# The first pass of a graph layer: MLP on pairs of node tiles, its steps spread over blocks, degree indicators eight tiles at a time

## What was changed

The MLP is taken on pairs of node tiles: its first product has 256 columns per matmul in place of 128, and its steps are spread over two blocks, so that a turned message is used in the block after the one that made it, and the second product in the block after the first. Attention has a bank of its own (`pM`), the MLP another (`pP`), and the transposed message takes the bank of the silu layers (`pH`) when these are through. The degree indicators are made with two VectorE instructions for eight tiles (a half block), one block ahead, in place of two per tile. Four bodies stand ahead of the loop, and after the last block four steps (`mix_tail`) finish the MLP.

The diff is cut to its core; of the functions of `Mix` only the new text is shown.

```diff
-        node, bin_ = sb("node", [P, 4, P], BF16), sb("bin", [P, 4, BINS], BF16)
+        node, bin_ = sb("node", [P, 2, G, P], BF16), sb("bin", [P, 2, G, BINS], BF16)
...
-        mix = Mix(k, c)
+        mix = Mix(k, c, pH)
+        FIRST = 4
...
-            body(0, 0, 0, 0, True)
-            with eng.Fori(0, (NB - 3) // 2) as i:
+            for b in range(FIRST):
+                body(b, b % 2, b // 2, False, dict(pair=b // 2 - 1, turn=b >= 1, mlp=b >= 2, done=False))
+            with eng.Fori(0, (NB - 3 - FIRST) // 2) as i:
                 for j in range(2):
-                    body(i * 2 + (j + 1), (j + 1) % 2, i + j, i + 1, False)
-            body(NB - 2, 1, (NB - 3) // 2, (NB - 1) // 2, False)
-            body(NB - 1, 0, (NB - 1) // 2, None, False)
+                    body(i * 2 + (j + FIRST), j, i + FIRST // 2, False, dict(pair=i + (FIRST // 2 - 1)))
+            for b in range(NB - 3, NB):
+                body(b, b % 2, b // 2, b == NB - 1, dict(pair=b // 2 - 1))
+
+        def mix_tail(eng, step):
+
+            for b in range(NB, NB + 4):
+                seq = dict(seq=min(b, NB + 1)) if step != mix.pe else {}
+                for d in range(DUOS):
+                    step(eng, b, b % 2, d, b // 2 - 1, attend=False, turn=b == NB, mlp=b < NB + 3, done=b % 2 == 0, **seq)
...
-                def codes(b, j, d):
-                    n = duo_of(b, d)
-                    dve.wait_ge(counted.sem, counted.of(n - 2))
-                    for u in range(2):
-                        g, s = 2 * d + u, (2 * d + u) % 4
-                        nc.vector.tensor_scalar(node[:, s, :], iota_b[:, :], keyb[:, j, g, 0:1], None, ALU.is_equal)
-                        m = nc.vector.tensor_scalar(bin_[:, s, :], iota_b[:, 0:BINS], keyb[:, j, g, 1:2], None, ALU.is_equal)
+                def codes(b, j, h):
+
+                    if not (isinstance(b, int) and b < 2):
+                        wait(dve, counted, duo_of(b - 2, 4 * h + 3))
+                    g = slice(h * G // 2, (h + 1) * G // 2)
+                    for to, wide, f in ((node, P, 0), (bin_, BINS, 1)):
+                        m = nc.vector.tensor_tensor(to[:, j, g, :], iota_b[:, 0:wide].unsqueeze(1).to_broadcast([P, G // 2, wide]),
+                                                    keyb[:, j, g, f:f + 1].to_broadcast([P, G // 2, wide]), ALU.is_equal)
                     m.then_inc(coded.sem, 1)
...
+                for h in range(2):
+                    codes(0, 0, h)
+
+                def body(b, j, own, last, mixing):
                     for d in range(DUOS):
-                        codes(b, j, d)
-                        if turn is not None and d == 3:
+                        if not last and d == 3:
                             mark(b + 1, 1 - j, own + j)
+                        if not last and d in (4, 6):
+                            codes(b + 1, 1 - j, d // 2 - 2)
                         if d == 5 and not (isinstance(b, int) and b + 2 >= NB):
                             wait(dve, attr_turned, b)
                             fetch_attr(b + 2, j)
-                        mix.dve(dve, b, j, d, first)
+                        mix.dve(dve, b, j, d, **mixing)
                 over_blocks(dve, body)
-                for d in range(DUOS):
-                    mix.dve(dve, NB, 1, d, last=True)
+                mix_tail(dve, mix.dve)
...
+                        pe.wait_ge(mix.turned_ready.sem, mix.turned_ready.of(b - 2))
...
-                    wait(pe, coded, duo_of(b, d))
-                    for s in (2 * d % 4, 2 * d % 4 + 1):
-                        m = nc.tensor.matmul(pD[:, 0:BINS], node[:, s, :], bin_[:, s, :], start=False, stop=True, skip_group_check=True)
+                    if d % 4 == 0:
+                        wait(pe, coded, b * 2 + d // 4)
+                    for g in (2 * d, 2 * d + 1):
+                        m = nc.tensor.matmul(pD[:, 0:BINS], node[:, j, g, :], bin_[:, j, g, :], start=False, stop=True, skip_group_check=True)
                     m.then_inc(counted.sem, 1)
 
-                def body(b, j, own, turn, first):
+                def body(b, j, own, last, mixing):
                     for d in range(DUOS):
-                        if turn is not None or d + AHEAD < DUOS:
+                        if not last or d + AHEAD < DUOS:
                             weights(*duo_ahead(b, j, d))
-                        if turn is not None and 1 <= d < 6:
+                        if not last and 1 <= d < 6:
                             prep(b + 1, 1 - j, d - 1)
                         degrees(b, j, d)
-                        mix.pe(pe, b, j, d, own, first)
+                        mix.pe(pe, b, j, d, pre=(up_silu, (b if last else b + 1) * 4 + 3), **mixing)
...
+        self.st, self.mv = sb("st", [P, 3, 6]), sb("mv", [P, 3, 2])
+        self.ve, self.sd, self.rs, self.nb = sb("ve", [P, 3]), sb("sd", [P, 3]), sb("rs", [P, 3]), sb("nb", [P, 3])
+        self.mlp = sb("mlp", [P, 2, D])
+        self.mn, self.mT, self.hid = sb("mn", [P, D]), sb("mT", [P, 2, 2, P]), sb("hid", [P, 4, 2 * P])
+        self.o1, self.o2 = sb("o1", [P, 2, D]), sb("o2", [P, 2, D])
+        self.pM = c.enter_context(nc.psum_tensor("m_pM", [P, 512], F32))
+        self.pP = c.enter_context(nc.psum_tensor("m_pP", [P, 512], F32))
+        self.pT = turn_bank
+        self.q_in, self.x_in = Signal(sem("q_in"), 16), Signal(sem("x_in"), 32)
+        s = lambda name, lead=LEAD: Signal(sem(name), lead=lead)
+        self.attended, self.projected, self.turned = s("attended"), s("projected"), s("turned")
+        self.hidden, self.mlp_out = s("hidden"), s("mlp_out")
...
+    def load_x(self, sp, pair, n, both):
+
+        sp.wait_ge(self.hidden.sem, self.hidden.of(pair * 2 - 1))
+        for h in range(2):
+            sp.dma_start(self.x[:, :, h, :], self.k.xtab[bass.ds(n + (h if both else 0), 1)].rearrange("a p (c v) -> p (a c) v", c=2))\
+                .then_inc(self.x_in.sem, 16)
...
+    def pe(self, pe, n, odd, d, pair, attend=True, turn=True, mlp=True, done=True, pre=None):
         nc, k, D = self.k.nc, self.k, self.k.D
+        def hidden(m_):
+            if m_ in (0, 2):
+                pe.wait_ge(self.hid_ready.sem, self.hid_ready.of(pair * 2 + m_ // 2 - 1))
+            at = (m_ % 2) * 2 * P
             for ch in range(4):
+                x = (self.x if ch < 2 else self.mT)[:, ch % 2].rearrange("p a b -> p (a b)")
+                m = nc.tensor.matmul(self.pP[:, at:at + 2 * P], self.w1[:, ch, m_ * P:(m_ + 1) * P], x, start=ch == 0, stop=ch == 3)
+            if m_ % 2:
+                m.then_inc(self.hidden.sem, 1)
+        if attend and d == 0:
+            wait(pe, self.q_in, n)
+            pe.wait_ge(self.normed.sem, self.normed.of(n - 1))
+            for w, at in ((k.KS, 0), (k.KV, D)):
+                for ch in range(2):
+                    m = nc.tensor.matmul(self.pM[:, at + ch * P:at + (ch + 1) * P], w[:, ch, :], self.q[:, ch * P:(ch + 1) * P],
+                                         start=True, stop=True)
+            m.then_inc(self.attended.sem, 1)
+        elif attend and d == 2:
             wait(pe, self.msg_T, n)
             for ch in range(2):
+                m = nc.tensor.matmul(self.pM[:, 0:D], self.msgT[:, ch, :], self.wm[:, ch, :], start=ch == 0, stop=ch == 1)
             m.then_inc(self.projected.sem, 1)
+        elif attend and d == 7:
             wait(pe, self.normed, n)
+            if pre is not None:
+                wait(pe, *pre)
             for ch in range(2):
+                m = nc.tensor.transpose(self.pT[:, ch * P:(ch + 1) * P], self.mn[:, ch * P:(ch + 1) * P], k.ident[:, :])
             m.then_inc(self.turned.sem, 1)
+        if not mlp:
+            return
+        if not odd and d in (1, 3, 5, 6):
+            if d == 1:
+                wait(pe, self.turned_ready, min(n - 1, k.NT - 1) if isinstance(n, int) else n - 1)
+                wait(pe, self.x_in, pair)
+                pe.wait_ge(self.mlp_kept.sem, self.mlp_kept.of(pair - 1))
+            hidden((1, 3, 5, 6).index(d))
+        elif odd and d in (1, 3):
+            h = d // 2
+            if h == 0:
+                wait(pe, self.hid_ready, pair * 2 + 1)
+            for ch in range(4):
+                m = nc.tensor.matmul(self.pP[:, h * D:(h + 1) * D], self.hid[:, ch, h * P:(h + 1) * P], self.w2[:, ch, :], start=ch == 0, stop=ch == 3)
+            if h == 1:
+                m.then_inc(self.mlp_out.sem, 1)
     def credit_dve(self, dve):
+        for s in (self.den_eps, self.den_inv, self.msg_T, self.stat, self.aggr, self.var_eps, self.rstd, self.shift,
+                  self.gained, self.acc_msg, self.acc_done):
+            s.credit(dve)
+    def dve(self, dve, n, odd, d, pair, attend=True, turn=True, mlp=True, done=True, seq=None):
         nc, k, D = self.k.nc, self.k, self.k.D
+        mlp = mlp and odd
+        seq = n if seq is None else seq
+        which = slice(0 if attend else 1, 3 if mlp else 1)
+        if attend and d == 0:
```

(152 more changed lines are left out.)

54 lines of the change are left out of this document (5 added, 49 removed).

## The computation

```python
h = silu(edge_attr @ fc_w1 * (1.0 / np.sqrt(8.0)))          # per edge
h = silu(h @ fc_w2 * (1.0 / np.sqrt(64.0)))
w = h @ fc_w3 * (1.0 / np.sqrt(64.0))
...
deg = segment_sum(ones(E), src, num_segments=N)
...
Z = 1.0 / (einsum('nlhd,nhd->nlh', Q, K.sum(axis=1)) + ATT_EPS)   # per node
msg = einsum('nlhd,nhdv,nlh->nlhv', Q, KV, Z) * L
msg = msg.reshape(N, L, C) @ Wm
msg = layernorm(msg, g1, b1)
h = concatenate([x, msg], axis=-1) @ W1
h = relu(h) @ W2
msg = layernorm(h, g2, b2)
return x + msg
```

## Where the time went without the edit

| what | value |
|---|---|
| time, median of 3 (lowest, highest) | 3691.01 us (3688.82, 3756.14) |
| the profiled execution | 3711.05 us, span 3709.3 us |
| whole span, busy | PE 79%, DVE 57%, ACT 53%, POOL 54% |
| 900 to 1400 us, busy of 500 us | PE 368.3, DVE 195.6, ACT 253.4, POOL 265.8 us; DMA share 0.25 |
| granted TensorE clock there, and in 1800 to 2900 us | 0.87, 0.97 |
| 700 to 1600 us: indicators, node (L847) and bin (L848) | 494 each, 275 ns and 260 ns |
| 700 to 1600 us: table loads of ScalarE (L1301, L779) | 31 each, 1283 ns |
| timeline at 1000 us: eight matmuls of 128x256 (L1217) | 1.99 us |
| timeline at 1020 us: gap between two scatters when the records are ready | 0.30 us |

### Profiler output for the unedited kernel

The page is one execution under the profiler, slowest core; times in us unless marked ns, Lnnn a source line. Parts: engine busy times, 40 slices in busy tenths (PEclk is TensorE's granted clock), DMA queues, the critical chain, the costliest instruction groups (busy, mean ns, idle before and its releaser), DMA issues. The chain is left out here.

```text
span 3709.3 us, 60117 instructions
## 1 busy us (share of the span) xinstructions
PE 2915.3 (79%) x12386; PEld 1781.7 (48%) x12387; DVE 2130.8 (57%) x6969; ACT 1965.0 (53%) x4779; POOL 2002.2 (54%) x1957
## 2 busy tenths in 40 slices
PE   1887777777777777777688889888888786599997
PEld 1775555555555554555333333333333385366665
DVE  4997333343333343333688888898888686232322
ACT  6443554445544455544577777777777524222222
POOL 4443555555555555555577777777777523432321
PEclk9998888888988898888899999999999875699998
DMA  6443222222222222222455656565565614212220
GB/s 180 154 152 120 95 89 89 90 89 89 90 90 86 92 90 89 89 90 84 150 193 189 201 192 203 194 197 191 190 202 195 131 50 152 72 58 91 74 82 8
DMA packets 232858, 460.11 MB, mean 124 GB/s; under 512 B 54374, under 2 KB 147450, under 8 KB 232552
## 3 DMA queue, kind: packets, MB, share of 16 engines
q0 software_dynamic: 88240, 239.90, 19.8%
q1 hardware_dynamic: 142966, 218.69, 18.1%
q10 hardware_dynamic: 1600, 0.92, 0.1%
HBM read 290.90 MB, written 175.17 MB: 126 GB/s over the span
## 5 line engine op out<-in xcount | busy, mean ns | idle before, releaser
L765 POOL DMA_INDIRECT rec<-e_rec,e_place x784 | 757.6, 966 | 675.2 <-ACT e_rec L801 517.0
L1129 PE MATMUL s_pO<-s_msg,s_eq 128*128 128x512 f32 x1664 | 911.1, 630 | 153.6 <-DVE s_msg L1100 131.1
L1006 POOL DMA_INDIRECT s_y<-ytab,s_w x832 | 883.0, 1061 | 265.3 <-issue 236.2
L1051 ACT COPY sums<-s_pO x832 | 482.5, 580 | 293.7 <-PE s_pO L1129 274.3
L800 ACT ACTIVATE e_rec<-e_pW,e_shb 128x128 f32<-128x128 f32 x784 | 245.2, 364 | 661.4 <-PE e_pW L906 652.8
L1129 PEld LDWEIGHTS s_pO<-s_msg,s_eq 128*128 128x128 f32 x1664 | 298.2, 195 | 553.3 <-issue 538.7
L1090 DVE TENSOR_TENSOR s_ev<-s_y,s_w 128x384 f32<-128x384 f32 x416 | 229.1, 551 | 165.9 <-DMA s_y<-ytab,s_w 147.3
L1125 PE MATMUL s_pO<-s_zero_b 128*128 128x512 bf16 x832 | 321.8, 387 | 0.0
L906 PE MATMUL e_pW<-e_fc,e_h 64*128 64x256 f32 x1568 | 299.7, 462 | 0.2 <-ACT e_rec L801 0.2
L1197 PE MATMUL m_pM<-m_x,w 128*128 128x128 f32 x784 | 191.4, 389 | 131.8 <-ACT m_mT L1315 78.3
L1032 ACT ACTIVATE s_eq<-iota,s_w 128x128 f32<-128x128 f32 x832 | 288.1, 396 | 11.6 <-DMA s_w<-rec 11.6
(11 more groups left out here) (308 smaller groups left out, 5252.4 us busy)
## 6 DMA issues: line engine op xcount, KB each, us to landing
s_w<-rec SPq DMA_DIRECT2D x208, 528.0 KB
s_y<-ytab,s_w POOLq DMA_INDIRECT x832
rec<-n_zer SPq DMA_DIRECT2D x99, 132.0 KB, 1.7
rec<-e_rec,e_place POOLq DMA_INDIRECT x784, 2.4
buf<-e_zeros SPq DMA_DIRECT2D x48, 172.0 KB, 2.1
x_w<-in_L_ffn_w SPq DMA_DIRECT2D x16, 512.0 KB, 5.3
x_w<-in_L_ffn_w SPq DMA_DIRECT2D x8, 1024.0 KB, 7.3
x_xb<-buf SPq DMA_DIRECT2D x8, 952.0 KB
```

Of the source, the lines that this page charges most:

```text
L765: pool.indirect_dma_start(k.rec, bass.IndirectOffsetOnAxis(ap=place[:, j, g:g + 1], axis=0), rec[:, j, g, :], None).then_inc(sent[j].sem, 16)
L1006: pool.indirect_dma_start(y[:, s_, :], None, k.ytab, bass.IndirectOffsetOnAxis(ap=w[:, c_, q, D + 1:D + 2].bitcast(I32), axis=0)).then_inc ...
L1051: nc.scalar.copy(k.sums[:, bass.ds(to, CNT)], pO[:, bass.ds(at, CNT)]).then_inc(kept.sem, 1)
L1129: nc.tensor.matmul(pO[:, bass.ds(at[q], CNT)], eq[:, m % 4, g % 2, :], msg[:, m % 4, g % 2, 0:8, :].rearrange("p a c -> p (a c)"), start=F ...
```

## Timing with the edit

Run time went down by 6.9%.

The changed kernel takes 3436.11 us (3428.24 to 3454.09, five runs) against 3693.61 us in the same measurement: a ratio of 0.931, 95% interval 0.9276 to 0.9344. It is faster, and the time lies inside the predicted range, 56 us above the predicted value. Each ratio here is taken over runs in the faster of the chip's two states alone, while a median may hold a slow run (3756.14 us among the five of the kernel before).

What follows compares the result with a forecast made beforehand. TensorE, with its waits for ScalarE, was taken to bound the first pass: 18 + 3.6 + 0.7 = 22.3 us per block. 49 blocks save 328 us, the tail returns 10: 3691 - 318 = 3373, stated as 3380; range 3310 to 3465 us.

Steps and rivals of the forecast that it cites:

- What bounds the pass: First pass: TensorE is nearest to its limit, at work 74% of the time, idle 7.6 of 29.0 us per block, always for ScalarE.
- TensorE's own work at full clock: First pass, per block: 29.0 us less 7.6 of idling and about 3.5 through the clock, about 18 us.
- The pairs as such: Pairing node tiles takes little off TensorE's work, since matmuls cost by their columns at full clock and the columns stay.
- The four waits removed: TensorE's four mix waits for ScalarE, 5.0 us per block, are covered by producing results one or more steps earlier.
- The wait that stays: TensorE's silu wait, 2.6 us per block, stays behind the table loads and lengthens by 0.5 to 1.5 us.
- if the clock stays high: Condition on the first pass's block time: about 22.3 us per block holds only with a high clock.
- 0.7 us: Third term of the first pass's block sum, 18 + 3.6 + 0.7 = 22.3 us, given without a named source.
- the forecast of 328 us for the blocks: First pass: 49 blocks, each 6.7 us shorter, save 328 us.
- The tail: After the first pass's blocks: the longer tail gives back about 10 us of the saving.
- GpSimd close behind: First pass: GpSimd's 16 scatters at 0.97 us, with 0.3 us between them, take 20.3 us per block.
- nobody waits: Degree indicators on VectorE: the change saves VectorE some of their time, but no engine waits for them.
- The 8.6 us per block: VectorE's time for the old indicators: 16 x (275 + 260) ns per block, of which the new ones save some.

## Afterwards

### Why the prediction was right, and where it was not

The main cause: TensorE's idle time in the first pass fell from 7.6 to 3.5 us per block, because the results that it consumes are now made one or more duos before it asks for them, and the degree indicators a block ahead. With the clock that came back with it, a block went from 28.9 to 23.3 us, the first pass from 1417.2 to 1140.9 us and the kernel from 3693.61 to 3436.11 us. Taking the slack of four steps away again (TensorE's transposes one duo earlier, ScalarE's gain and bias and its two ReLUs one or two duos later), with everything else left as changed, brought 2.7 us of idle time per block and 130 us of the first pass back, 3607.65 us in all.

- **What bounds the pass.** The prediction took TensorE's own work at full clock, 18 us per block, and its waits for ScalarE to set the block. That held: each experiment's block moved with TensorE's idle time and its clock, in either direction. In a run with matmuls of zeros in its long wait, at a granted clock of 1.00, TensorE was at work 19.6 us per block, 18.1 without the zeros. By that estimate the block of 28.9 us before was 18.1 of work, 7.6 of waiting and 3.2 through the clock, and the block of 23.3 us after 18.1, 3.5 and 1.7.
- **The pairs as such.** The prediction said that the pairing takes little off TensorE, since a matmul costs by its columns. It held: with 128 columns per matmul and twice as many of them the kernel took 3419.27 us, no more than with 256.
- **The four waits removed.** The waits for attention and MLP, 5.0 us per block, were to go; 4.5 went (0.5 us are left, over half of it a new wait for the bank that the turned message now shares with the silu layers).
- **The wait that stays.** The wait for the silu was to grow from 2.6 us to between 3.1 and 4.1; it measured 3.0. In an even block, where the first product of a pair is made, the two table loads of ScalarE, 1.28 us each, and a ReLU stand ahead of the silu. The Trainium skill, page "ScalarE: Activation LUTs", section "What ACT_TABLE_LOAD costs", gives 1283 ns for the load, and the trace agrees (1283 ns mean); the drain of about 1380 ns that it adds is not seen here, where the square root starts 1.29 us after the start of its load.
- **The step that failed: "if the clock stays high".** The sum was 18 us of work at full clock, 3.6 us of waiting for the silu and 0.7 us, 22.3 us per block; it measured 23.3. The work was right; the waits were 3.0 and 0.5 us, and no row stands behind the 0.7. What the sum put at nothing was the clock, although it left the wait for the silu standing: behind this wait of 2.4 to 3.2 us the matmuls ran at nearly double length (2.05 in place of 1.11 us), and the granted clock from 900 to 1400 us was 0.92. With that wait filled with matmuls of zeros the granted clock was 1.00, a block took 21.7 us and the first pass 1061.3 us: the clock cost 1.6 us per block, 79.6 us in all, and the forecast of 328 us for the blocks met 276. The waits that the sum took 0.8 us too long hid half of that, which is luck. That the clock has a level of 1.2 and one of 2.4 GHz, and that activity and not a boost decides between them, is what the Trainium skill says on its page "TensorE: Matmul & The Clock Gate", section "What's actually happening"; the fill, which adds only activity, agrees with it.
- **The tail.** 10 us were to come back behind the blocks; the tail took 8 more, the start 3, the remaining stages 8.
- **GpSimd close behind.** The prediction put 16 scatters at 20.3 us, with 0.97 us for each. In the changed kernel one took 1.01 us in the mean from 700 to 1400 us, beside the wide indicator instructions, which makes 21.0 us of a block of 23.3 (an estimate).
- **What the prediction got right only for the two kernels it compared: "nobody waits" for the indicators.** In the kernel before that is so: given the new indicators alone, it kept its time (ratio 0.9987, interval 0.9956 to 1.0018). But the spread of the steps over two blocks moves the attention's reciprocal (1.75 us) to the block's first duo on VectorE, ahead of the next duo's indicators. With the spread and the old indicators, two instructions per tile in the block that uses them, TensorE waited 2.4 us per block for them, the clock fell to between 0.82 and 0.86, and the kernel took 3657.09 us. Of the first pass's 276 us, the indicators alone brought 6, the spread with the old indicators 65, both together 276. What counts is that they are made a block ahead: made there with two instructions per tile they gave the same first pass, 1140.9 us. The 8.6 us per block that the prediction took for the old indicators was also too much: it added up durations of instructions that overlap; on the timeline they start 0.31 us apart per tile, 5 us per block.

Left open: no run puts back by itself what took away the two waits for the hidden halves (2.1 us per block before), or the two banks swapped from tile to tile. Their share of the 146 us of the first pass that the four steps did not bring back is argued from the waits in the traces and not shown. The wait for the silu, in front of which the table loads stand, was not taken away itself; no run without them was made.

### What to carry to other kernels

Where one engine is the bound and yet idles a quarter of its time, look for each wait's producer and move it one step earlier in its engine's list; then look for what the moved step now stands ahead of, since a part of a change that is worth nothing alone (here the indicators, 6 us) may be what keeps the rest from being lost (211 us). A wait of TensorE can cost more than its length, so read the granted clock beside it: in this pass a new wait of 2.4 us per block for the indicators cost 4.3, while 2.7 us more of waiting for ScalarE cost 2.6, with the clock as it was. A sum that assumes the full clock needs a look at the waits that will be left.

### What the runs showed of the hardware

- Matmuls of zeros in a wait are worth having: 24 of them in each block (1.5 us) raised the granted clock of the pass from 0.92 (900 to 1400 us) to 1.00 and made it 79.6 us shorter.
- The same columns in twice as many matmuls kept a higher clock, 0.95 in place of 0.92, with the same waits; at full clock the narrow form is 3% slower (1.96 us from the first product to the next step, 1.90 for the wide one). Why the clock differs stays open.
- The wide indicator instruction slows the scatters that run beside it. One scatter took 1.76 us, and the mean is 1014 ns with eight tiles per instruction against 963 ns with one tile, from 700 to 1400 us. The timeline of the changed kernel:

```profile
1008.03 1.23 DVE L864 TENSOR_TENSOR e_node<-e_iota_b,e_keyb 128x1024 bf16<-128x1024 bf16 x1
1008.33 1.76 POOL L782 DMA_INDIRECT rec<-e_rec,e_place  x1 [0.31 <-issue]
```

It costs nothing as long as GpSimd is not the bound: both forms gave 1140.9 us. That a VectorE instruction with two inputs in SBUF contends with GpSimd's reads is what the Trainium skill says on its page "SBUF — State Buffer", section "Who interferes with whom"; the trace agrees as far as the form with two tensor inputs is the slower one for GpSimd. The same section infers that such an instruction leaves the making of DMA descriptors alone; here GpSimd's scatters did get longer, by 51 ns in the mean, and the measurement decides. That the shared port is the cause was not tested.
